# Splitting q and k in two 11-bit parts instead of three bf16 parts, with maxima per 128 queries, in a 16-head causal attention and MLP kernel

**Trace summary.** One profiled execution on the slowest core, in us unless ns is written; L12 is line 12 of the kernel. 1 busy time (PEld: TensorE's weight loads), 2 busy tenths in 40 slices (PEclk: granted clock), 3 DMA queues, 4 the chain that ended last, 5 costly groups with the idle time before them and its releaser, 6 DMA issues.

```text
span 520.5 us, 10937 instructions
## 1 busy us (share of the span) xinstructions
PE 435.7 (84%) x3177; PEld 179.1 (34%) x3177; DVE 322.3 (62%) x1308; ACT 230.3 (44%) x293; POOL 196.0 (38%) x371
## 2 busy tenths in 40 slices
PE   3654899995994999879949995999599978999992
PEld 1321233341331433323314332333233322566752
DVE  5485567873782678637736784678357831677662
ACT  2110456662661466536616653556335664332230
POOL 8200123532342234404512452254213332276755
PEclk9999999997997799979969998899758997999997
DMA  3787010563058105810680067025500000001011
GB/s 108 253 284 182 12 34 4 179 157 72 3 185 193 33 1 184 198 26 2 217 185 6 16 217 174 2 94 180 115 2 3 23 2 2 1 21 40 23 40 40
DMA packets 52201, 45.69 MB, mean 88 GB/s; under 512 B 8128, under 2 KB 49088, under 8 KB 52160
## 3 DMA queue, kind: packets, MB, share of 16 engines
q1 hardware_dynamic: 52160, 45.24, 30.8%
HBM read 23.86 MB, written 20.97 MB: 86 GB/s over the span
## 4 chain that ended last, share of the span: by engine, by line
PE 64%; SPq 13%; issue 8%; DMA 7%; DVE 5%; ACT 2%; POOL 1%; DVEq 0%; POOLq 0%
PE psum L379 14%; PE psum L364 14%; PE psum L349 13%; SPq L243 5%; DMA qx<-nm_T 5%; SPq L236 5%; PE psum L481 4%; PE psum L469 4%; PE psum L319 4%; PE psum L471 4%; PE psum L308 4%; DMA scr_k<-parts 2%; DVE psum L609 2%; SPq L273 1%; PE psum L332 1%
## 5 line engine op out<-in xcount | busy, mean ns | idle before, releaser
L609 DVE CUSTOM_DVE_ANT_0 psum<-psum,mask 128x64 f32<-128x64 f32 (+7 forms) x512 | 225.2, 482 | 133.4 <-PE psum L364 105.3
L518 ACT ACTIVATE pt<-psum 128x1024 f32<-128x1024 f32 x160 | 163.8, 1024 | 141.5 <-PE psum L349 139.6
L787 POOL TENSOR_SCALAR_AFFINE_SELECT pt<-pt 128x512 f32<-128x512 f32 x128 | 79.7, 634 | 225.9 <-ACT pt L518 225.9
L364 PE MATMUL psum<-kx,qx 96*64 96x448 bf16 (+7 forms) x1024 | 129.1, 328 | 20.3 <-DVE negmax L609 19.8
L349 PE MATMUL psum<-qx,kx 99*128 99x384 bf16 (+3 forms) x512 | 107.0, 325 | 34.2 <-DMA qx<-nm_T 32.5
L379 PE MATMUL psum<-pt,vx 128*32 128x512 f32 (+3 forms) x1024 | 105.1, 487 | 0.3 <-ACT pt L518 0.3
L364 PEld LDWEIGHTS psum<-kx,qx 96*64 96x64 bf16 x1024 | 40.7, 113 | 127.9 <-DVE negmax L609 64.6
L609 DVE DVE_READ_ACCUMULATOR2_ANT negmax<- 128x1 f32 x512 | 72.6, 142 | 0.0
L349 PEld LDWEIGHTS psum<-qx,kx 99*128 99x128 bf16 x512 | 36.9, 101 | 76.4 <-issue 46.1
L379 PEld LDWEIGHTS psum<-pt,vx 128*32 128x32 f32 x1024 | 21.3, 111 | 32.9 <-issue 32.4
L585 ACT ACTIVATE sg<-psum 128x512 f32<-128x512 f32 x24 | 14.3, 597 | 38.1 <-PE psum L469 38.1
(11 more groups left out here) (55 smaller groups left out, 280.4 us busy)
## 6 DMA issues: line engine op xcount, KB each, us to landing
scr_q<-parts SPq DMA_DIRECT2D x24, 384.0 KB, 3.4
scr_k<-parts SPq DMA_DIRECT2D x24, 384.0 KB, 3.6
qx<-scr_q SPq DMA_DIRECT2D x32, 288.0 KB
kx<-scr_k SPq DMA_DIRECT2D x32, 288.0 KB
qx<-nm_T SPq DMA_DIRECT2D x192, 2.0 KB, 1.7
xa<-L_attn_x SPq DMA_DIRECT2D x8, 256.0 KB, 9.7
res<-L_attn_x SPq DMA_DIRECT2D x8, 256.0 KB, 9.1
out<-yo SPq DMA_DIRECT2D x8, 256.0 KB, 2.3
```

The costliest lines, as they stand in the source:

```text
L364: last = pe.matmul(mx_ps[(MX_BANKS * g + bank) % 2][64 * f:64 * f + 64, col:col + width], qx[u][0:KZ, h, 64 * i:64 * i + 64], kx[u][0:KZ, ...
L518: act.activation(pt[g % 2][:, 2 * s:2 * s + 2, :], st_ps[(g * SLOTS + s) % 2], ACT.Exp, scale=SM_SCALE).then_inc(exp_done, 1)
L609: last = dve.tensor_tensor_reduce(seg, seg, mask[:, T - width:T], -1.0, -MASKED, ALU.add, ALU.min, negmax[g % 2][:, QG * pair + i:QG * pai ...
L787: pool.affine_select(out=blocks, in_=blocks, pattern=[[0, HG], [1, P]], compare_op=ALU.is_ge, fill=0.0, base=0, channel_multiplier=-1).the ...
```

**Timings so far.**

- median of three runs: 524.27 us
- profiled execution: 522.22 us, span 520.5 us
- mean granted TensorE clock: 0.921 of full speed
- busy: TensorE, VectorE, ScalarE, GpSimd: 435.7, 322.3, 230.3, 196.0 us
- busy by TensorE line: maxima (L364), scores (L349), values (L379): 129.1, 107.0, 105.1 us
- VectorE on one bank of 128x512 with the mask: 699 ns
- longest waits of TensorE for the maxima transfer: 32.5 us in 7 places
- last exp of the attention: before 440 us; the first in 50 to 60 us

**Task.**

```python
x = L0_attn_x                                   # (8, 512, 128) float32
q, k, v = split(x @ w_qkv)                      # 16 heads of 8 channels each
att = einsum('bhtd,bhsd->bhts', q, k) / sqrt(8)
att = softmax(where(causal, att, -inf))
x = layernorm(x + einsum('bhts,bhsd->bhtd', att, v))
h = silu(x @ (w_gate / 127).T) * (x @ (w_up / 127).T)   # 384 hidden, int32 weights
out = layernorm(x + h @ (w_down / 127).T)
```

**Patch.** q and k are split in two parts, the first rounded by a copy to the float32r type; four products of parts stack as 32 rows. Two heads share the partitions: one in rows 0 to 63, one in rows 64 to 127, so that each product uses 33 or 35 rows of one half. The operands of scores and maxima are now float32r. The maxima go by 128 queries of one head on all partitions, in ten full banks per group in place of nine partly filled ones; the causal mask is added by two small bf16 matmuls per bank, and VectorE takes plain maxima without a mask. Three PSUM banks take turns for these, and for the turned maxima and output. The negated maxima are split in two parts and loaded with two DMAs instead of six. The values of two groups accumulate in one bank, which is copied, turned and normalised once per two groups. The rows of q and k of a batch are read back in two separate pairs of groups instead of all at once. The start has more constants to build (mask parts, zeros and ones of the whole q and k tiles).

```diff
-MX_BANKS = 9
-PARTS = 3
-TERMS = PARTS * PARTS
-KQ = TERMS * D
-BF16_ONES = (1 + 127 / 2 ** 16)
-KZ = 96
-KS = KZ + PARTS
-NM_DMAS = 16 * PARTS * 2
+TERMS = 4
+KD = TERMS * D
+KM = KD + 1
+KS = KD + 3
+MX = 10
 LAG = 2
...
+def max_blocks(k):
+    if k < HG:
+        return [(k, 3, 0)]
+    if k < 2 * HG:
+        return [(k - HG, 2, 0), (k - HG, 0, 384)]
+    return [(k - 2 * HG, 1, 0), (k - 2 * HG + 2, 1, 256)]
+MX_PLACE = (0, 1, 2, 3, 5, 6, 7, 8, 9, 10)
+NM_PLACE = 4
+OT_PLACE = 11
...
-        mx_ps = [psum[:, 4, :], psum[:, 5, :]]
-        pv_ps = psum[:, 6, :]
-        misc = psum[:, 7, :]
+        mx_ps = [psum[:, 4, :], psum[:, 5, :], psum[:, 6, :]]
+        pv_ps = psum[:, 7, :]
...
+                for n, scr in enumerate((scr_q[u], scr_k[u])):
+                    for part, made in enumerate((hi_made, lo_made)):
+                        sp.wait_ge(made, 2 * b + n + 1)
+                        terms = (scr[:, 2 * part:2 * part + 2, :], scr[:, part::2, :])[n]
+                        sp.dma_start(terms, parts[:, n, part, :].unsqueeze(1).to_broadcast([P, 2, T])).then_inc(scr_written, 16)
+            def read_rows(b, u, g):
+                half, par = g // 2, g % 2
+                sp.wait_ge(scr_written, SCR * b + SCR)
+                for dst, scr in ((qx[u], scr_q[u]), (kx[u], scr_k[u])):
+                    src = scr.rearrange("(a e y d) r t -> a y (d r) e t", a=2, e=2, y=4, d=D)
+                    for f in range(2):
+                        sp.dma_start(dst[64 * f:64 * f + KD, 2 * g:2 * g + 2, :],
+                                     src[half, 2 * f + par]).then_inc(qk_loaded[u][g], 16)
             def load_negmax(m, u, g):
                 sp.wait_ge(nm_copied, m + 1)
-                for t in range(PARTS):
-                    for f in range(2):
-                        h = g * HG + 2 * f
-                        sp.dma_start(qx[u][KZ + t:KZ + t + 1, h:h + 2, :].rearrange("p e (i q) -> p (e i) q", q=64),
-                                     nm_T[t * 2 * QG:(t + 1) * 2 * QG, 64 * f:64 * f + 64]).then_inc(nm_loaded, 16)
+                for f in range(2):
+                    sp.dma_start(qx[u][64 * f + KM:64 * f + KS, 2 * g:2 * g + 2, :]
+                                 .rearrange("r e (i q) -> r (e i) q", q=P),
+                                 nm_T[g % 2][16 * f:16 * f + 16, :]).then_inc(nm_loaded, 16)
...
-                if prep:
-                    sp.wait_ge(xt_made, b + 2)
-                    load_x(b + 2)
-                x_b = x_v[bass.ds(b, 1)].rearrange("a p n c -> (a p) n c")
-                sp.dma_start(res[:, bass.ds(NB * b, NB), :], x_b).then_inc(res_in, 16)
                 for n in range(NG):
                     if more or n + 2 < NG:
                         load_negmax(NG * b + n + 2, fills(i, u, n + 2)[1], (n + 2) % NG)
+                    if n == 0:
+                        if prep:
+                            sp.wait_ge(xt_made, b + 1)
+                            sp.dma_start(xa[u][:], x_of(b + 2)).then_inc(x_in[u], 16)
+                        sp.dma_start(res[:, bass.ds(NB * b, NB), :], x_of(b)).then_inc(res_in, 16)
+                        if more:
+                            for g in (2, 3):
+                                sp.wait_ge(st_full, SLOTS * NG * b)
+                                read_rows(b + 1, 1 - u, g)
                     if n == 2 and prep:
                         for g in range(NG):
-                            sp.wait_ge(qk_loaded[u][g], 32 * fills(i, u, 0)[0])
+                            sp.wait_ge(qk_loaded[u][g], LOADED * fills(i, u, 0)[0])
                         write_parts(b + 2, u)
-                if prep:
-                    sp.wait_ge(st_full, SLOTS * NG * b + SLOTS * NG)
-                    read_rows(b + 2, u)
+                    if n == 3 and prep:
+                        sp.wait_ge(st_full, SLOTS * NG * b + SLOTS * 2)
+                        for g in range(2):
+                            read_rows(b + 2, u, g)
...
-                take_misc((nm_copied, m + 1))
-                pe.transpose(misc[:, 0:P // 2].bitcast(BF16),
-                             nm_parts[:].rearrange("p t c -> p (t c)"), identb[:]).then_inc(nm_turned, 1)
-            def turn_out(G):
-                pe.wait_ge(ot_copied, G + 2)
-                take_misc((attn_made, G + 2))
-                transposes4(misc, oT[:]).then_inc(o_turned, 1)
-            def score_slot(G, u, g, s):
-                if s == 0:
-                    pe.wait_ge(nm_loaded, NM_DMAS * G + NM_DMAS)
-                if not (isinstance(G, int) and G == 0 and s < 2):
-                    pe.wait_ge(exp_done, SLOTS * G + s - 1)
+                pe.transpose(mx_ps[NM_PLACE % 3][:, 0:P], nm_parts[:], identf[:]).then_inc(nm_turned, 1)
...
+                        col, width, at = key_block_place(hh, j)[1], T - P * j, 64 * (hh % 2)
+                        last = pe.matmul(pair[:, bank % 2, col:col + width],
+                                         kx[u][at:at + KS, 2 * g + hh // 2, P * j:P * j + P].bitcast(F32R),
+                                         qx[u][at:at + KS, 2 * g + hh // 2, P * j:T].bitcast(F32R),
+                                         start=(n == 0), stop=(n == len(blocks) - 1), skip_group_check=True)
                 last.then_inc(st_full, 1)
...
+            def maxima(u, g, k):
+                bank, at = mx_ps[MX_PLACE[k] % 3], 64 * (k % 2)
+                blocks = max_blocks(k)
+                for n, (hh, i, col) in enumerate(blocks):
+                    width = P * (i + 1)
+                    pe.matmul(bank[:, col:col + width],
+                              qx[u][at:at + KM, 2 * g + hh // 2, P * i:P * i + P].bitcast(F32R),
+                              kx[u][at:at + KM, 2 * g + hh // 2, 0:width].bitcast(F32R),
+                              start=(n == 0), stop=False, skip_group_check=True)
+                diag = [(col + P * i) // P for _, i, col in blocks]
+                diagonal = bank.rearrange("p (m c) -> p m c", c=P)[:, diag[0]:NB:max(1, diag[-1] - diag[0]), :]
+                for part in range(2):
+                    dst = diagonal[:, :, 64 * part:64 * part + 64]
+                    mask = tri[at:at + 64, 2 + part, 0:64 * len(diag)].rearrange("p (m c) -> p m c", c=64)
+                    last = pe.matmul(dst, tri[at:at + 64, part, :], mask, start=False, stop=(part == 1),
+                                     skip_group_check=True)
                 last.then_inc(mx_full, 1)
...
+                for hh in range(HG):
+                    bank, col = key_block_place(hh, j)
+                    at = (j * H + 8 * half + 2 * hh + par) * VW + (VW // 2) * (1 - par)
+                    last = pe.matmul(pv_ps[VW * hh:VW * hh + VW, P * j:T], vx[u][:, at:at + VW],
+                                     pt[g % 2][:, bank, col:col + T - P * j], start=(j == 0 and par == 0),
+                                     stop=(j == NB - 1 and par == 1), skip_group_check=True)
...
+            def group(G, S=None, M=None, NM=None, PV=None, before=None, X=None, OT=None, after_ot=None):
+                for s in range(SLOTS):
+                    if S is not None:
+                        u, g, freed = S
+                        if s == 0:
+                            pe.wait_ge(nm_loaded, NM_LOADED * G + NM_LOADED)
+                            for sem_, value in freed:
+                                pe.wait_ge(sem_, value)
+                        elif s == SLOTS - 1 and X is not None:
+                            pe.wait_ge(exp_done, SLOTS * G + SLOTS - 1)
+                        elif not (isinstance(G, int) and G == 0 and s == 1):
+                            pe.wait_ge(exp_done, SLOTS * G + s - 1)
+                        else:
+                            pe.wait_ge(wff_copied, 3)
+                        scores(u, g, s)
+                    if M is not None:
+                        m, um, gm, filled = M
+                        if s == 0:
+                            pe.wait_ge(qk_loaded[um][gm], LOADED * filled)
+                        for k in (2 * s, 2 * s + 1):
+                            if not (isinstance(m, int) and m == 0 and k < 3):
+                                if k < 2:
+                                    pe.wait_ge(mx_reduced, MX * m - 1 + k)
+                                elif k == 2 and before is not None:
+                                    pe.wait_ge(*before)
+                                elif k == 6 and NM is not None:
+                                    pe.wait_ge(nm_copied, NM + 1)
+                                elif k > 2:
+                                    pe.wait_ge(mx_reduced, MX * m + (1, 3, 4, 4, 5, 6, 7)[k - 3])
+                            maxima(um, gm, k)
+                    if s == 1 and NM is not None:
+                        pe.wait_ge(mx_reduced, MX * M[0] + 2 if M is not None else MX * GROUPS)
+                        turn_negmax(NM)
+                    if PV is not None and s < 3:
```

(241 more changed lines are left out.)

379 lines of the change are left out of this document (138 added, 241 removed).

**Predicted.** TensorE and VectorE together were taken to bound the attention at 8 to 9 us a group: start 58 + groups 272 + read-back 15 + MLP 80 = 425 us. The forecast was 422 us, range 385 to 465 us.

**After the run.** New time over old: 1.051, so slower.

The changed kernel took 570.89 us (median of ten runs, 549.19 to 582.9) against 526.47 us before, run beside it. The ratio is 1.051 (95% interval 1.043 to 1.060), 5% slower; it compares the least disturbed runs of each kernel, while the two medians stand 8% apart. The profiled execution took 581.85 us, span 580.1 us. It is one of the longer ones: over the changed kernel's runs the time moves with the mean granted TensorE clock, from 549.19 us at 0.647 to 582.9 us at 0.587. Before the clock was 0.921.

The account below looks back on a forecast made before the run.

Parts of the forecast that it names:

- at a granted clock somewhat under full: Attention groups: TensorE's clock stays near full, so a group takes 8 to 9 us, 272 us for 32 groups.
- The way to the slower side that I named: Scores and maxima: float32r costs what float32 does, 14.6 us a group, about 600 us in all; slower had chance 0.05.
- an undisturbed group of four heads: Attention: one group without stalls, set by TensorE and VectorE together, 8.5 us, taken 32 times.
- VectorE's maxima: Attention, per group: plain maxima over ten full banks at 0.6 to 0.65 us each, about 6.5 us.
- the halves of the rows overlap: Score and maxima matmuls: neighbouring products lie in different halves of the rows and may overlap; no separate size given.
- the start a little longer: Before the attention: constants on GpSimd add a few microseconds, about 58 us.
- 2 us a batch: Reading back q and k: halves and two transfers leave perhaps 2 of 10 us per batch, 15 us in all.
- Float32r as the sole cause: Follow-up theory for scores and maxima: float32r keeps the clock low; with 64 rows, about 0.6 and 550 to 580 us.
- Pairing as the sole cause: Follow-up theory: two matmuls at once in different halves keep the clock low; with 64 rows, 550 to 580 us.
- Few rows as the sole cause: Follow-up theory: lighting only 33 to 35 of 64 rows keeps the clock at half; with 64 rows, 430 us.

**Why the prediction was wrong.**

The forecast was 422 us (385 to 465; the sum itself gives 425), faster. The change made the kernel 5% slower, medians 570.89 against 526.47 us, ratio 1.051.

**The main cause is TensorE's clock.** From 74 us to the end of the attention at about 500 us the granted clock stays at 0.50, while TensorE is busy for up to 20.00 of 20 us. The untouched float32 value matmuls, eight instructions of 1.06 us at full clock, take 1.93 us, and a group of four heads 13.0 us instead of 9.7 us. The clock stays down because the score and maxima matmuls now use few rows, 33 to 35 where it was 96 to 99 (four stacked products of parts in 32 rows), and have float32r operands.

What the runs show of the two:

- With the same float32r matmuls reading 64 rows of their half, the added ones adding nothing to the scores that softmax keeps, the kernel took 432.89 us at a clock of 0.92, 17% faster than the kernel before.
- With 33 to 35 rows kept and the operands read as bf16, it took 440.35 us at 0.82 to 0.88. So few rows alone don't hold this kernel at half clock, and neither does float32r alone.
- In the kernel before, which is bf16 throughout and pairs nothing, cutting only the score matmuls from 99 to 35 rows gave 630.65 us for 522.65 us. There the cut in rows, with the maxima left out of the scores by the same edit, kept TensorE at half clock for long stretches, from 66 to 249 us by the durations of the value matmuls (1.94 us).

At half clock the group with bf16 operands took 11.9 us in place of 13.0 us, with the same rows and columns. Why rows and type move the clock is not shown.

The clock's fall came after idle time: it went from 1.00 to 0.50 between 72 and 74 us, after TensorE had been busy for 0.64 of 2 us. But being busy did not bring it back: TensorE was busy for 20.00 of 20 us at 0.50 (140 to 160 us). At equal clock added rows took no time: up to 48 us the executions with 33 to 35 and with 64 rows are nearly the same, and at full clock four score instructions of 384 and 128 columns step in 0.35 us over 35 rows (65.91 to 66.26 us) and in 0.34 us over 64 (305.56 to 305.90 us).

**The failed step**: "at a granted clock somewhat under full". I read the mean of 0.921 before as a property of a busy TensorE, and found TensorE busier after the change, so I left the clock nearly as it was. It was 0.59 to 0.65. I priced rows only by time, where they were free (those 0.35 and 0.34 us), and float32r only by its rate, and neither by what it does to the clock. The way to the slower side that I named, float32r products that cost as much as float32 ones, is not what happened: a 512-column float32 product took 1.06 us at full clock, while two float32r scores of 512 columns passed in 0.59 us at half clock.

**Terms of the sum that held, once the clock was up.** I had 8.5 us for an undisturbed group of four heads; with 64 rows it was 8.5 us (302.79 to 311.31 us). I had 6.5 us a group for VectorE's maxima; it was busy with them for 6.4 us (204.7 / 32). That the halves of the rows overlap was right and worth more than I thought: over all 128 rows, where the next step began 0.55 us after two 512-column scores instead of 0.34 us, a group took 12.0 us at full clock and the kernel 524.03 us, at a clock of 0.95 to 0.98.

**Terms that were mis-sized.** I had the start a little longer, 58 us for the 54 us before the first scores. It became 19 us shorter: the first exp came at 36.75 us, where it came at 55.69 us before. The constants on GpSimd do stand on the chain at the start, up to 15.4 us. But the 8.4 us transfer of the parts, the issues behind it and the 6.4 us landing of the maxima, which held the start before, are no longer on it. I kept 2 us a batch, 15 us in all, beside the undisturbed groups. With 64 rows the steps of a group average 9.8 us ((348.7 - 45.9) / 31), so it was 1.3 us a step and about 39 us in all. Waits for the maxima transfer are not part of it: none by TensorE is left among the listed ones (32.5 us before). What I left out is the projection of the next batch to q, k and v (matmul chains of 1.9 and 1.1 us, once per batch), 9.7 us of waits for VectorE's low parts, and the stretches at half clock behind these waits. The start and this term nearly cancel, so that 432.89 us is only 11 us from the forecast is partly luck.

**The rivals.** Float32r as the sole cause fell to the run with float32r and 64 rows, which reached 0.92, and to the bf16 kernel before, which slowed with its rows cut. Pairing as the sole cause fell to the same two runs: one is paired and fast, the other unpaired and slow. Few rows as the sole cause fell to the run with few rows in bf16. What stands is that few rows and float32r together held the changed kernel at half clock.

**What to carry to other kernels.**

In this kernel fewer rows saved no time by themselves (0.35 us a step over 35 rows, 0.34 us over 64, at full clock). With float32r operands they left the granted clock at 0.50 from 74 to about 500 us, where eight value matmuls take 1.93 us in place of 1.06 us; against the same kernel with 64 rows that came to 117 to 138 us in all. So a forecast for a narrower contraction needs a line for the clock, and a run behind that line.

Here the clock was at 0.50 while TensorE was busy for up to 20.00 of 20 us, and what brought it to a mean of 0.92 was to let the matmuls read 64 rows, with zeros in the added rows of one operand (the other held ones). It is an edit of a few slices, to be tried before the schedule is touched: it gave 432.89 us, 17% faster than the kernel before, where the change alone was 5% slower. Reading the operands as bf16 gave nearly as much, 440.35 us, at a loss of precision, since the lower halves of the words are left out. All this was seen in one kernel and the one it came from; no run shows it of another.

The clock is to be checked also by an untouched matmul's duration: with the score matmuls of the kernel before cut to 35 rows, the column read 1.00 from 66 to 249 us, while the value matmuls took 1.94 us for the 1.06 us of full clock.

**What the runs showed of the hardware that was not expected.**

- A TensorE busy for 20.00 of 20 us (140 to 160 us) ran at 0.50 with 33 to 35 float32r rows per matmul. With 64 rows at the same schedule the clock rose to 1.00 around 49 us and came back to it after each of eight falls between 68 and 354 us, each over within three windows of 2 us. All added rows of the scores held zeros in one operand, and all but two of the maxima: the clock rose with added products of zero.
- With the 33 to 35 rows read as bf16 the mean clock was 0.82 to 0.88 instead of 0.59 to 0.65. The mean weight load of the scores was 99 ns in place of 305 ns, at different mixes of both clocks.
- Widening only the scores or only the maxima gave mean clocks of 0.81 to 0.88 out of stretches at 0.50 and at 1.00 (70 and 105 of 200 windows of 2 us with the scores widened, 71 and 111 with the maxima).
- Two 64-row halves of float32r at once: two 512-column scores step in 0.34 us at full clock (303.78 to 304.12), against 0.55 us over 128 rows, where the next step starts at 308.11 us.
- With the score matmuls of the kernel before cut to 35 rows, the granted clock was shown as 1.00 from 66 to 249 us, while the value matmuls took 1.94 us, their duration at half clock. The kernel before shows the same at 65.74 us: 1.87 us under a column of 1.00.
